# Attention and mixture-of-experts layer: the small products leave the exponentials' PSUM ring and join that of the plain scores

**Profiler page.** The page is one execution under the profiler, slowest core; times in us unless marked ns, Lnnn a source line. Parts: engine busy times, 40 slices in busy tenths (PEclk is TensorE's granted clock), DMA queues, the critical chain, the costliest instruction groups (busy, mean ns, idle before and its releaser), DMA issues.

```text
span 552.6 us, 9668 instructions
## 1 busy us (share of the span) xinstructions
PE 483.2 (87%) x2975; PEld 171.2 (31%) x2975; DVE 422.3 (76%) x997; ACT 342.4 (62%) x666; POOL 331.6 (60%) x761
## 2 busy tenths in 40 slices
PE   3599999999999999999999999999998624999920
PEld 2132223222322332232233223223222312677720
DVE  6899899988998999899989989998941430344453
ACT  2028877888888888878787887887796111222100
POOL 5965444545385658858885885787375574254540
PEclk9559999999999999999999999999999575999975
DMA  7346656456554454362533444264110002245258
GB/s 207 59 76 120 107 140 115 95 117 116 124 102 99 105 103 96 72 90 43 96 62 58 67 77 83 37 104 59 19 25 3 5 4 59 84 122 145 63 187 301
DMA packets 127915, 50.39 MB, mean 91 GB/s; under 512 B 105850, under 2 KB 120012, under 8 KB 127864
## 3 DMA queue, kind: packets, MB, share of 16 engines
q1 hardware_dynamic: 123064, 44.82, 38.9%
q0 software_dynamic: 3072, 2.52, 1.6%
q10 hardware_dynamic: 1728, 2.43, 1.2%
HBM read 13.64 MB, written 14.78 MB: 51 GB/s over the span
## 4 chain that ended last, share of the span: by engine, by line
PE 75%; DMA 6%; DVE 5%; POOL 4%; issue 4%; ACT 3%; SPq 2%; POOLq 0%; ACTq 0%; DVEq 0%
PE ps L476 20%; PE ps L451 16%; PE ps L462 11%; PE ps L577 6%; PE ps L591 5%; PE ps L520 5%; PE ps L510 3%; ACT probs L642 3%; PE ps L482 2%; POOL dispatched_rows L1251 2%; DVE neg_max L927 2%; PE ps L515 2%; DMA qm<-qa 1%; DMA probs<-expert_rows 1%; PE ps L524 1%
## 5 line engine op out<-in xcount | busy, mean ns | idle before, releaser
L927 DVE TENSOR_REDUCE neg_max<-ps 128x1 f32<-128x512 f32 x512 | 322.6, 681 | 30.3 <-PE ps L462 28.7
L642 ACT ACTIVATE probs<-ps 128x512 f32<-128x512 f32 x512 | 275.1, 600 | 57.9 <-PE ps L451 57.5
L476 PE MATMUL ps<-probs,va 128*25 128x512 f32 x1024 | 135.6, 602 | 0.1
L462 PE MATMUL ps<-ks,qs 64*128 64x512 bf16 x512 | 128.9, 390 | 0.6 <-DVE neg_max L927 0.5
L451 PE MATMUL ps<-qm,ks 64*128 64x512 bf16 x512 | 124.8, 387 | 4.5 <-ACT probs L642 1.7
L451 PEld LDWEIGHTS ps<-qm,ks 64*128 64x128 bf16 x512 | 32.2, 92 | 176.7 <-ACT probs L642 143.9
L1251 POOL DMA_INDIRECT dispatched_rows<-rec,slot x56 | 56.0, 1000 | 17.5 <-issue 15.7
L1132 POOL TENSOR_SCALAR qa<-neg_max 128x16 bf16<-128x16 f32 x32 | 8.4, 263 | 82.0 <-DVE neg_max L927 81.9
L1295 POOL DMA_INDIRECT expert_rows<-q,meta x32 | 31.3, 979 | 37.2 <-DVE q L995 31.4
L462 PEld LDWEIGHTS ps<-ks,qs 64*128 64x128 bf16 x512 | 35.7, 96 | 20.9 <-DVE neg_max L927 13.3
L520 PE MATMUL ps<-yT,rw_s 128*128 128x512 f32 x64 | 37.8, 683 | 0.8 <-ACT yT L676 0.8
(11 more groups left out here) (158 smaller groups left out, 550.1 us busy)
## 6 DMA issues: line engine op xcount, KB each, us to landing
expert_rows<-blank SPq DMA_DIRECT2D x16, 256.0 KB, 2.9
w<-in_L_ffn_ew_dram SPq DMA_DIRECT2D x16, 256.0 KB, 3.1
probs<-expert_rows SPq DMA_DIRECT2D x16, 256.0 KB, 5.3
dispatched_rows<-blank SPq DMA_DIRECT2D x4, 520.0 KB, 3.1
rec_l<-dispatched_rows SPq DMA_DIRECT2D x8, 260.0 KB, 3.8
x_all<-in_L_attn_x_dram SPq DMA_DIRECT2D x8, 256.0 KB, 4.4
out_dram<-probs ACTq DMA_DIRECT2D x8, 256.0 KB, 4.7
dispatched_rows<-rec,slot POOLq DMA_INDIRECT x64, 2.2
```

What stands on the lines that cost most here:

```text
L462: pe.matmul(dve_bank("plain", X, 2 * u + i), qs[X % 2][head, pair, tt * P:(tt + 1) * P], ks[X % 4][head, pair, :], start=True, stop=True). ...
L476: mm = pe.matmul(acc[32 * h:32 * h + VSTEP, :], va[b % 3][:, st, at:at + VSTEP], probs[:, st, h, :], start=(n == 0 and st == 0), stop=(n = ...
L642: act.activation(probs[:, st, 2 * pair + i, :], act_bank("exp", G, 2 * j + i), ACT.Exp, scale=SCALE).then_inc(act_read, 1)
L927: v.tensor_reduce(neg_max[X % 2][:, pair, tt, i, :], dve_bank("plain", X, 2 * u + i), AXIS.X, ALU.max, negate=True).then_inc(dve_read, 1)
```

**Starting point.**

- time, median of 3 (lowest to highest): 554.08 us (553.29 to 554.65)
- profiled execution: time, span: 554.34 us, 552.6 us
- granted TensorE clock, mean of the span: 0.928
- TensorE busy in the span: 483.2 us (87%)
- VectorE busy: 422.3 us (76%)
- ScalarE busy: 342.4 us (62%)
- GpSimd busy: 331.6 us (60%)

**Reference program.**

```python
# attention (w_att_val folds query and key into one 8x8 product per head)
xw  = einsum('bhtd,hde->bhte', x_h, w_att_val)
att = softmax(einsum('bhte,bhse->bhts', xw, x_h) / sqrt(d))
o   = einsum('bhts,bhsd->bhtd', att, x_h_of(x @ wv_w.T + wv_b)) @ out_w.T + out_b
# router and experts
logits = relu(x @ rw1 + rb1) @ rw2 + rb2
vals, ids = top_k(logits, 2); probs = softmax(vals)
pos  = cumsum(one_hot(ids)) - 1; keep = pos < 512
disp = rows gathered per expert; h = relu(disp @ ew1 + eb1); eo = h @ ew2 + eb2
y    = sum over the two choices of eo * probs * keep
# x = x + attention(layernorm(x)); x = x + ffn(layernorm(x))
```

**Change tried.** The ring of three banks now holds exponentials alone. The four other banks take plain scores and all small products in turn, those that ScalarE reads as well as those that VectorE reads. The order of instructions on each engine stays. A bank's former reader can now be either engine, so a table built with the program names, for each turn, the reader and its count, and three semaphores are added for the small products (filled, read by ScalarE, read by VectorE).

```diff
-ACT_BANKS, BANK_ACC, DVE_BANKS = 3, 3, 4
+ACT_BANKS, BANK_ACC, SIDE_BANKS = 3, 3, 4
@@ def turns():
-    act, dve = {}, {}
+    act, side, light = {}, {}, {}
+    read, used = {"max": 0, "act": 0, "dve": 0}, {}
+
+    def turn(key, reader):
+        bank = len(side) % SIDE_BANKS
+        read[reader] += 1
+        side[key] = bank, read[reader], used.get(bank)
+        used[bank] = reader, read[reader]
...
             if live(X, NG):
                 for i in range(2):
-                    dve["plain", X, 2 * u + i] = len(dve)
+                    turn(("plain", X, 2 * u + i), "max")
             for name, reader, i, part in small_uses(G, j):
-                mine = act if reader == "act" else dve
-                mine[name, i, part] = len(mine)
-    return act, dve
+                turn((name, i, part), reader)
+                light[name, i, part] = len(light) + 1
+    return act, side, light, read
...
-        def dve_bank(name, i, part=0):
-            return ps[:, BANK_ACC + 1 + DVE_TURN[name, i, part] % DVE_BANKS, :]
+        def side_bank(name, i, part=0):
+            return ps[:, BANK_ACC + 1 + SIDE[name, i, part][0], :]
...
+            def bank_free(name, i, part):
+                former = SIDE[name, i, part][2]
+                if former:
+                    reader, number = former
+                    pe.wait_ge(dve_read if reader == "max" else light_act if reader == "act" else light_dve, number)
...
             def plain(X, u, i):
-                need(pe, dve_read, dve_turn("plain", X, 2 * u + i) - DVE_BANKS)
+                bank_free("plain", X, 2 * u + i)
...
-            def small(name, reader, i, part):
-                if reader == "act":
-                    need(pe, act_read, act_turn(name, i, part) - ACT_BANKS)
-                    bank = act_bank(name, i, part)
-                else:
-                    need(pe, dve_read, dve_turn(name, i, part) - DVE_BANKS)
-                    bank = dve_bank(name, i, part)
+            def small(name, i, part):
+                bank = side_bank(name, i, part)
+                bank_free(name, i, part)
...
-                mm.then_inc(act_full if reader == "act" else dve_full, 1)
+                mm.then_inc(light_full, 1)
```

More of the change, by code:

```diff
@@ L135, in turns, with max_turn, light_turn, light_reads @@
                 for i in range(2):
-                    dve["plain", X, 2 * u + i] = len(dve)
+                    turn(("plain", X, 2 * u + i), "max")
             for name, reader, i, part in small_uses(G, j):
-                mine = act if reader == "act" else dve
-                mine[name, i, part] = len(mine)
-    return act, dve
-ACT_TURN, DVE_TURN = turns()
+                turn((name, i, part), reader)
+                light[name, i, part] = len(light) + 1
+    return act, side, light, read
+ACT_TURN, SIDE, LIGHT, READS = turns()
 def act_turn(name, i, part=0):
     return ACT_TURN[name, i, part] + 1 if i >= 0 else 0
-def dve_turn(name, i, part=0):
-    return DVE_TURN[name, i, part] + 1 if i >= 0 else 0
+def max_turn(X, n):
+    return SIDE["plain", X, n][1] if X >= 0 else 0
+def light_turn(name, i, part=0):
+    return LIGHT[name, i, part] if i >= 0 else 0
+def light_reads(name, i, part=0):
+    return SIDE[name, i, part][1] if i >= 0 else 0
 def half(i):
@@ L286, in build @@
         act_full, act_read = sem("act_full"), sem("act_read")
+        light_full, light_act, light_dve = sem("light_full"), sem("light_act"), sem("light_dve")
         dve_full, dve_read = sem("dve_full"), sem("dve_read")
@@ L353, in queries @@
                 sp.wait_ge(split_done, X + 1)
-                need(sp, dve_full, dve_turn("plain", X - 2, UNITS - 1))
+                need(sp, dve_full, max_turn(X - 2, UNITS - 1))
                 sp.dma_start_transpose(stacked(qs[X % 2]), flat(qa[X % 4])).then_inc(qT_in[X % 2], 16)
@@ L459, in plain @@
                     pe.wait_ge(*landed(qT_in, X))
-                need(pe, dve_read, dve_turn("plain", X, 2 * u + i) - DVE_BANKS)
+                bank_free("plain", X, 2 * u + i)
                 head = slice(STACK * i, STACK * i + STACK)
-                pe.matmul(dve_bank("plain", X, 2 * u + i), qs[X % 2][head, pair, tt * P:(tt + 1) * P],
+                pe.matmul(side_bank("plain", X, 2 * u + i), qs[X % 2][head, pair, tt * P:(tt + 1) * P],
                           ks[X % 4][head, pair, :], start=True, stop=True).then_inc(dve_full, 1)
@@ L471, in values @@
                         need(pe, av_out, G // 2)
-                    pe.wait_ge(act_read, act_turn("qv", G // GB, 1))
+                    pe.wait_ge(light_act, light_reads("qv", G // GB, 1))
                 pe.wait_ge(act_read, act_turn("exp", G, HG * st + HG - 1))
@@ L495, in small @@
                 elif name == "oT":
-                    pe.wait_ge(dve_read, dve_turn("avT", GB // 2 * i + GB // 2 - 1))
+                    pe.wait_ge(light_dve, light_reads("avT", GB // 2 * i + GB // 2 - 1))
                     mm = token_transposes(bank, lambda tt: o_tok[:, tt, :, :].rearrange("p h d -> p (h d)"))
@@ L506, in small @@
                 elif name == "qv":
-                    pe.wait_ge(act_read, act_turn("zT", i))
+                    pe.wait_ge(light_act, light_reads("zT", i))
                     for n in range(2):
@@ L512, in small @@
                 elif name == "out":
-                    pe.wait_ge(act_read, act_turn("oT", i))
+                    pe.wait_ge(light_act, light_reads("oT", i))
                     for tt in range(TT):
@@ L518, in small @@
                     pe.wait_ge(loaded, 16 * 3)
-                    pe.wait_ge(act_read, act_turn("yT", i))
+                    pe.wait_ge(light_act, light_reads("yT", i))
                     mm = pe.matmul(bank, rw1_s[:, part * P:(part + 1) * P], yT[:, :], start=True, stop=True)
                 elif name == "logT":
-                    pe.wait_ge(act_read, act_turn("hid", i, HC - 1))
+                    pe.wait_ge(light_act, light_reads("hid", i, HC - 1))
                     for c in range(HC):
@@ L526, in small @@
                 elif name == "logit":
-                    pe.wait_ge(act_read, act_turn("logT", i))
+                    pe.wait_ge(light_act, light_reads("logT", i))
                     for tt in range(TT):
@@ L560, in _ @@
                         values(G, (j - 3) // 2)
-                    for use in small_uses(G, j):
-                        small(*use)
+                    for name, reader, i, part in small_uses(G, j):
+                        small(name, i, part)
             def rows_T(e, r):
@@ L605, in _ @@
             pe.wait_ge(act_read, len(ACT_TURN))
-            pe.wait_ge(dve_read, len(DVE_TURN))
+            pe.wait_ge(dve_read, READS["max"])
+            pe.wait_ge(light_act, READS["act"])
+            pe.wait_ge(light_dve, READS["dve"])
             pe.wait_ge(av_out, NG // 2)
@@ L645, in read_out @@
             def read_out(name, i, part):
-                src = act_bank(name, i, part)
+                src = side_bank(name, i, part)
                 func, bias = ACT.Copy, 0.0
@@ L649, in read_out @@
                     dst = oT[:, :]
-                    need(act, dve_full, dve_turn("out", i - 1))
+                    need(act, light_full, light_turn("out", i - 1))
                 elif name == "zT":
                     dst = zT[:, :]
-                    need(act, act_full, act_turn("qv", i - 1, 1))
+                    need(act, light_full, light_turn("qv", i - 1, 1))
                 elif name == "yT":
                     dst = yT[:, :]
-                    need(act, act_full, act_turn("hid", i - 1, HC - 1))
+                    need(act, light_full, light_turn("hid", i - 1, HC - 1))
                 elif name == "qv":
@@ L660, in read_out @@
                     need(act, split_done, GB * (i - 1))
-                    act.wait_ge(act_full, act_turn(name, i, part))
+                    act.wait_ge(light_full, light_turn(name, i, part))
                     act.activation(q[i % 2][:, tiles, :], both[:, :, 0, :], ACT.Copy)
@@ L667, in read_out @@
                     dst, func, bias = hid[:, part, :], ACT.Relu, b_hid[:, NE * HC + part:NE * HC + part + 1]
-                    need(act, act_full, act_turn("logT", i - 1))
+                    need(act, light_full, light_turn("logT", i - 1))
                 elif name == "rank":
@@ L673, in read_out @@
                     dst = logT[:, :]
-                    need(act, dve_full, dve_turn("logit", i - 1))
-                act.wait_ge(act_full, act_turn(name, i, part))
-                act.activation(dst, src, func, bias=bias).then_inc(act_read, 1)
+                    need(act, light_full, light_turn("logit", i - 1))
+                act.wait_ge(light_full, light_turn(name, i, part))
+                act.activation(dst, src, func, bias=bias).then_inc(light_act, 1)
             for G in range(FIRST, LAST):
@@ L687, in _ @@
                         act.wait_ge(av_part, TT * G)
```

(54 more changed lines are left out.)

**Predicted.** TensorE was taken to set the pace, with VectorE close behind and full in g = 1. Of 16 us removed, 10.5 us is given back, so 5.5 us saved: 548.5 us, range 541 to 558 us.

**Outcome.** Change in run time: -1.2%.

The changed kernel takes 546.93 us (median of 4 runs, 546.55 to 547.46) against 553.68 us (median of 4 runs, 552.79 to 554.65) for the kernel before: a ratio of 0.988, 95% interval 0.9859 to 0.9901. It is 6.75 us faster, 1.2%.

A forecast was written before the change was run, and what follows sets the result against it.

The forecast's parts named there:

- The cause: Behind a small product, a score for the exponentials waits for ScalarE to free its bank; the change removes 0.49 us.
- The size of what is removed: About 4 splits a batch across g = 2, 3 and 0: at most 2.0 us each batch, 16 us in eight.
- The size of what is given back: Plain scores waiting on VectorE, together with g = 1, eat some two thirds of the gain, 10.5 us.
- What a new split costs: In g = 2, 3 and 0, bursts of VectorE's side work can split a slot again, at 0.49 us.
- VectorE's limit in g = 1: VectorE is full in g = 1, 10.87 of 10.90 us, so that group gives back nothing.

**Why the prediction was right, and where it missed.**

The forecast was 548.5 us; the kernel takes 546.93 us.

**The cause.** In the kernel before, the second of the two scores for the exponentials in the slot behind a small product had to wait until ScalarE had read the exponential only two back, because the small product had taken one turn of the ring of three. The two scores, which else start 7 ns apart and overlap, then started 0.48 to 0.49 us apart behind oT, zT and yT (the transposes of the attention's output, of a batch's input and of the router's input), and each of these slots lasted 0.47 to 0.48 us longer. With the exponentials alone in their ring that wait is gone. With only the old wait put back and the new banks kept, the kernel took 557.48 us, 10.5 us more than the changed kernel. This was the mechanism named ahead of the result.

**The size of what is removed.** The prediction took four splits of 0.49 us a batch, 2.0 us, or 16 us in all. With VectorE's row maxima halved in both kernels, so that next to nothing is given back, the changed kernel is 16.2 us faster than the kernel before (535.62 against 551.79 us), 2.17 us a batch (46.72 against 48.89). The sum was met, its parts were not: there are three whole splits and not four, 0.48 us behind oT, 0.47 behind zT and 0.48 behind yT. One of them lies in g = 1, where the prediction had none, and none in g = 3. The other 0.7 us is in smaller pieces at hid, rank and logT (products of the router), which the sum did not have. That the two faults cancel is luck.

**The size of what is given back.** Two thirds, 10.5 us, were guessed from VectorE's 1 us of free time a group; 16.2 - 6.75 = 9.5 us was measured. The term was right in size, but it was a guess and not a sum over slots, so the closeness of the forecast is luck in this part too. It also depends on which step is taken first: with the small products moved but the old wait kept, the kernel took 3.9 us more than before the change (557.48 against 553.60 us), and only then did taking the wait away bring 10.5 us.

**What a new split costs: this step missed.** The prediction said that VectorE's lag splits a slot again at the same 0.49 us. Slots are split again, but now between the two plain scores, and at other prices. The two scores for the exponentials start within 0.02 us of each other in these slots; the plain scores start 0.74 us apart in slot 7 of g = 0, 0.31 us in slot 7 of g = 2 and 0.25 us in slot 3 of g = 1. Set beside the changed kernel with halved maxima, these slots last 0.74, 0.28 and 0.24 us longer. Slots 6 of g = 0 and of g = 2, where the small product itself waits for VectorE, last 0.13 us longer each. Together that is 1.5 of the 1.6 us a batch that the halved maxima save. Two of the three splits, and 1.3 of the 1.5 us, come with oT and the second hid product (a router layer). Each of these comes two slots behind avT, the product whose readout takes VectorE longest: a reciprocal of 0.35 us and two multiplications of 0.29 us, where the residual sum takes 0.68 us. With only these two products moved the kernel took 557.34 us, 3.7 us more than before the change.

**VectorE's limit in g = 1: this missed too.** The prediction said that g = 1 gives back nothing since VectorE is full there. The window it read, 242.00 to 252.90 us, was cut short; the group runs from 241.64 to 253.79 us, with VectorE busy in 12.12 of 12.15 us. Full as it was, VectorE did not set the length of the group: with halved maxima and nothing else changed g = 1 still took 12.11 us, because its slot behind zT waited for ScalarE. The change made g = 1 shorter, 12.12 to 11.86 us, and g = 0 longer, 12.02 to 12.38 us. The two together took 24.14 us before, 24.25 us after and 24.17 us when oT alone was moved back. That these agree is no single limit: with halved maxima the kernel before took 24.08 us for them, the changed kernel 23.09 us. So before the change ScalarE's reads held them, after it VectorE's maxima. The gain of the steady batches lies wholly in g = 2 (0.31 us) and g = 3 (0.50 us). Moving oT back, which shortened g = 0 by 0.38 us, brought no gain that can be told (546.42 us), because the slot behind zT in the next group grew by 0.30 us: there the plain scores started 0.54 us apart instead of 0.25, and the wait ended with a maximum of VectorE's. A wait removed from one slot was taken up in another.

The Trainium skill's page TensorEngine Tiling (Array Packing), under PSUM Bottleneck, says that packing speeds up TensorE but not the evacuation of PSUM, which may become the limit. The trace agrees: the maxima, 323.5 us of VectorE's time, hold back 9.5 of the 16.2 us.

The Trainium skill's page Perfetto Trace Analysis, under Identifying the Most-Contended Engine, warns that matmul busy time is a poor measure of how close TensorE is to its limit. The trace agrees: before the change TensorE was busy in 375.27 of 380 us, and in 373.52 of 380 us in the kernel with halved maxima, which did 90 more instructions in that time.

Not settled: with both oT and the second hid product back, a steady batch took 48.06 us instead of 48.36, which is 1.5 us over five batches, yet the median of the whole kernel was 546.96 us, no less than with the whole change. In the profiled executions 0.71 us of it went where the first score started that much later (38.98 against 38.27 us). Why it started later, and where the other runs lost the rest, was not tried.

**What to carry to other kernels.**

A short product in a small ring of banks costs more than its own time: it shortens by one the look-ahead of the tiles behind it. Where two matmuls overlap only while they start together, the slot lasts longer by about as much as the second starts late: here 0.08 us for a second score 0.09 us late, 0.16 for 0.17 and 0.48 for 0.48. Look for pairs that stand apart in the chain (x1, x1) where they else stand together (x2), since busy time hides them. Before moving such a product to another engine's ring, look at how near that engine is to full over several groups, not in one, and do not take a full engine for the limit before it has been made light: a wait taken from one slot of a full engine comes back in a later one. To see what a change is worth without the second limit, make that engine's work light in both kernels and compare.

**What was not expected of the hardware.**

A score of 64 rows for the exponentials has the same mean duration in both kernels, 387 ns before and 386 ns after, though three slots in each steady batch were split before; the loss is seen only in the starts (two scores 0.48 us apart instead of 7 ns). And halving the elements of a row maximum did not halve it: 681 ns for 512, 419 ns for 256, so by a straight line through these two, an estimate, 419 - (681 - 419) = 157 ns of one do not depend on the length.
